# Holding GpSimd's row scatters to two in flight in a mixture-of-experts kernel

## The chip, the cores and the metric

The kernel runs on one core of one Trainium2 chip. The metric is the device time of one execution in microseconds (us). The kernel before has a median of 2128.3 us over three runs (2127.93 to 2131.94). The engines are called TensorE (matmuls, PE in the profile), VectorE (DVE), ScalarE (ACT), GpSimd (POOL) and SyncE (SP); SyncE and GpSimd issue DMA transfers from their instruction queues.

## The reference

The input is 8 x 1024 tokens of 128 features. Two layers follow each other, each an attention and a mixture of experts on a layer norm, each added to its input. What the change touches is the first layer's experts:

```python
logits = x @ gate_w.T                      # 14 experts
probs = jax.nn.softmax(logits, axis=-1)
top2_p, top2_i = jax.lax.top_k(probs, 2)
w = top2_p / jnp.maximum(top2_p.sum(-1, keepdims=True), 1e-10)
hh = jax.nn.gelu(jnp.einsum('nd,edf->nef', x, w1) + b1, approximate=False)
all_out = jnp.einsum('nef,efd->ned', hh, w2) + b2
moe_out = w[:, 0:1] * out0 + w[:, 1:2] * out1   # the rows of all_out that top2_i names
result = jnp.clip(x + moe_out, -100.0, 100.0)
```

The kernel does not compute all 14 experts for all tokens. It sorts the tokens by expert and computes each token for its two experts only.

## The kernel before, in words

The program is a row of stages, each a block of five instruction streams, one per engine, that all meet at the stage's end: projections, attention (until about 970 us), the routing of the first experts (`route2`, about 975 to 1112 us), the experts (`experts`, to about 1313 us), a second, linear attention (`linear`), the routing of the second experts (`capacity`) and those experts (`experts` again, other sizes). `wait_ge(sem, v)` holds an engine's stream until the semaphore has the value v; a DMA adds 16 to its semaphore when all of it has landed. `apart(eng, sem, v, passed)` is a wait that stands on an instruction of its own, line 74, ahead of whatever follows.

**Routing.** The 8192 tokens are 64 tiles of 128, and 8 batches of 8 tiles (`KT` = `ST` = 8). Per batch TensorE projects the attention's output, VectorE adds it and takes the moments, ScalarE normalises into `XN`, TensorE gives the gate logits, and VectorE finds each token's two experts and its place in each of their regions. The places of a batch are in `SLOT` with line 1200. GpSimd then scatters: `scatter_rows` (line 964) is one indirect DMA that writes the 128 rows (512 bytes each, 64 KB) of one tile of `XN` to the rows of `xs`, in device memory, that `SLOT` names for choice k (0 or 1). A batch has 16 scatters. GpSimd does five batches in the routing stage (`SOONER` = 5, 80 scatters, one wait by `apart` ahead of each batch), adding to `rows_out[b % 2]`, and waits for all of them before it leaves the stage. SyncE meanwhile loads the attention's output and writes zeros behind the regions (lines 1025, 953 and 960), ScalarE some of the zeros; VectorE works out the table of blocks at the end. At the stage's end (line 972) each engine's queue drains, GpSimd signals the others, and the next stage begins.

**Experts.** The rows of `xs` are worked on in 78 blocks of 256. The table puts blocks first that the first five batches fill by themselves: at least `SURE` = 27 of them, blocks 0 to 26. SyncE loads block j + 4 (`load`, lines 1352 and 1353, into one of four buffers `e_xb`) once TensorE has turned block j, and then stores the result of block j - 1 (line 1375). TensorE turns a block with two matmuls (line 1301), multiplies by w1 (line 1308), ScalarE applies the gelu (line 1329), TensorE multiplies by w2 (line 1316), VectorE adds the bias (line 1349) and copies weights for the block three ahead (line 1366). GpSimd, at the same time, issues the other 48 scatters, of batches 5 to 7, onto `late_out`. SyncE waits for all 48 between the load of block 26 and that of block 27. It is the only one to wait for them.

The other indirect DMAs of GpSimd that the text refers to are the gather of `ln_rows` in `linear` (line 1605, with the multiplication of line 1613 behind it) and the scatter of `out` in the last stage (line 1372), which waits for `e_y` of line 1346 by `apart`; there each scatter is also waited for, two blocks later.

Of the kernel before, what the change touches and what calls it, by code (L numbers as in the profile page):

```python
# [28 lines left out]
B, T, D = 8, 1024, 128  # L29
NTOK = B * T  # L30
TILES = NTOK // P
# [6 lines left out]
KT = T // P  # L38
# [32 lines left out]
def apart(eng, sem, value, passed):  # L71

    eng.wait_ge(sem, value)
    eng.sem_inc(passed, 1)  # L74
# [805 lines left out]
SOONER = 5  # L880
# [82 lines left out]
def scatter_rows(pool, xs, SLOT, XN, t, k):  # L963
    return pool.indirect_dma_start(xs[:, :], bass.IndirectOffsetOnAxis(ap=SLOT[:, 2 * t + k:2 * t + k + 1], axis=0),  # L964
                                   XN[:, t * D:(t + 1) * D], None)


def route2(nc, c, X, XN, GATE, SLOT, MARKS, JUMPS, tabs, o0, xs, wo, wg, oT):
# [3 lines left out]
    with ExitStack() as ctx:  # L972
# [8 lines left out]
        ST = KT  # L981
# [25 lines left out]
        rows_out = [sem(f"rows_out{i}") for i in range(2)]  # L1007
# [10 lines left out]
        @block.sync  # L1018
        def _(sp):
            for n in range(2, GROUPS):  # L1020
                b, i = n // 2, n % 2
                if n >= 4:
                    apart(sp, y_d, n - 3, passed)
                for cc in range(2):
                    sp.dma_start(oT[n % 4][:, cc, :], o0[b * H0 + cc * 4:b * H0 + cc * 4 + 4, :, i * GT:(i + 1) * GT]
                                 .rearrange("h d t -> (h d) t")).then_inc(oT_in[n % 4], 16)
            sp.wait_ge(zeros_d, 1)
            zero_surplus(sp, xs, lambda n: zeros[:, :, :], E0, surplus_of(2, E0), surplus_out)
            sp.wait_ge(tabs_d, 1 + TAIL_STEPS)
            zero_tails(sp, xs, lambda e: zeros[:, :, :], tabs, range(0, E0 // 2), E0, tails_out[0])  # L1030
            sp.wait_ge(surplus_out, surplus_of(2, E0) * 16)
            sp.wait_ge(tails_out[0], E0 // 2 * 16)
# [214 lines left out]
        @block.gpsimd  # L1247
        def _(pool):
            for b in range(SOONER):
                apart(pool, slot_d, b + 1, passed)  # L1250
                for t in range(b * ST, (b + 1) * ST):
                    for k in range(2):
                        scatter_rows(pool, xs, SLOT, XN, t, k).then_inc(rows_out[b % 2], 16)
            for i in range(2):
                pool.wait_ge(rows_out[i], len(range(i, SOONER, 2)) * ST * 2 * 16)


def experts(nc, c, name, odd, E, F, act_fn, tabs, blocks, surplus, weights, xs, ys, named, rest=None):
# [4 lines left out]
    with ExitStack() as ctx:  # L1263
# [27 lines left out]
        late_out, moved_d = [sem(f"late_out{i}") for i in range(2)], sem("moved")  # L1291
# [59 lines left out]
        def load(sp, j, s, q):  # L1351
            row = sp.value_load(tabs["row"][0:1, bass.ds(j, 1)], min_val=0, max_val=E * REGION + surplus * BT - BT)  # L1352
            sp.dma_start(xb[s][:, :, :], xs[bass.ds(row, BT), :].rearrange("(p t) d -> p t d", p=P)).then_inc(rows_in[s], 16)  # L1353

        def turned(sp, j, s, q):
            apart(sp, pxT_d, j + 1, passed)

        def used(sp, j, s, q):
            apart(sp, y_d, Y0 + j + 1, passed)
# [8 lines left out]
        def store(eng, j, s, q):  # L1368
            if named:
                apart(eng, y_d, Y0 + j + 1, passed)  # L1370
                for t in range(NT):
                    eng.indirect_dma_start(ys[:, :], bass.IndirectOffsetOnAxis(ap=row_of[s][:, t:t + 1], axis=0),  # L1372
                                           y[s][:, t, :], None, bounds_check=NTOK - 1, oob_is_err=False).then_inc(y_out[s], 16)
            else:
                eng.dma_start(ys[bass.ds(j * BT, BT), :].rearrange("(p t) d -> p t d", p=P), y[s][:, :, :]).then_inc(y_out[s], 16)

        def stored(eng, j, s, q):

            apart(eng, y_out[s], (q + 1) * (16 * NT if named else 16), sent)

        def steps(eng, first, end, *parts):


            def step(r, k):
                for offset, part in parts:
                    m = k + offset
                    part(eng, r * AHEAD + m, m % AHEAD, r + m // AHEAD)

            rounds = (end - first) // AHEAD
            with eng.Fori(0, rounds) as r:  # L1390
                for k in range(first, first + AHEAD):
                    step(r, k)
            for k in range(first + rounds * AHEAD, end):
                step(0, k)

        @block.sync
        def _(sp):
            for s in range(AHEAD):
                load(sp, s, s, 0)
            if named:  # L1400
                steps(sp, 0, blocks - AHEAD, (0, used), (AHEAD, load))
            else:
                turned(sp, 0, 0, 0)
                load(sp, AHEAD, 0, 1)
                whole = SURE - AHEAD
                steps(sp, 1, whole, (0, turned), (AHEAD, load), (-1, used), (-1, store))
                for i in range(2):
                    sp.wait_ge(late_out[i], len(range(i, B - SOONER, 2)) * KT * 2 * 16)
                steps(sp, whole, blocks - AHEAD, (0, turned), (AHEAD, load), (-1, used), (-1, store))
                for j in range(blocks - AHEAD - 1, blocks):  # L1410
                    used(sp, j, j % AHEAD, j // AHEAD)
                    store(sp, j, j % AHEAD, j // AHEAD)

        @block.gpsimd
        def _(pool):
            if named:
                pool.sem_inc(sent, SENT0)
                store(pool, 0, 0, 0)
                store(pool, 1, 1, 0)
                steps(pool, 2, blocks, (0, store), (-2, stored))  # L1420
                for j in (blocks - 2, blocks - 1):
                    stored(pool, j, j % AHEAD, j // AHEAD)
            else:
                for t in range(SOONER * KT, TILES):
                    for k in range(2):
                        scatter_rows(pool, xs, rest[0], rest[1], t, k).then_inc(late_out[(t // KT - SOONER) % 2], 16)
                for s in range(AHEAD):
                    pool.wait_ge(y_out[s], 1 + len(range(s, blocks, AHEAD)) * 16)

# [850 lines left out]
```

## Time and profile before

| what | value |
|---|---|
| median of three runs | 2128.3 us (2127.93 to 2131.94) |
| the profiled execution, its own time | 2124.24 us |
| its span, first to last instruction | 2122.5 us |
| mean granted TensorE clock | 0.892 of full speed |
| busy, share of the span | PE 79%, DVE 69%, POOL 66%, ACT 55% |
| routing stage | about 975 to 1112 us |
| first experts' stage | about 1112 to 1313 us |

All rows come from one profiled execution. In a timeline each row is an instruction or a run of equal ones: start in us from the span's start, busy us, engine, line, operation, what it writes <- what it reads, and in brackets how long the engine had been idle and what ended that. An engine's name with a q is its instruction queue. A row `xs<-XN,SLOT` is a scatter: its busy time is GpSimd's, and the data land later. In a table of waits each row is who waited for whom: us in total, times, longest.

### The profile page before, as it was taken

Reading aid. Unit: us, or ns where it says so; the run is one execution under the profiler, and the core shown is the slowest. Engines: PE = TensorE matmul, PEld = TensorE weight load, DVE = VectorE, ACT = ScalarE, POOL = GpSimd, SP = SyncE. Lnnn points to the kernel's source line nnn. Section 1 sums busy time; section 2 is a strip of 40 time slices with the busy share of each in tenths; the row PEclk is TensorE's granted clock in tenths of the full one; section 3 lists DMA queues with packets and bytes.
Section 4 is the critical chain, followed back from the end, with each engine's and each line's share of the span. In section 5 each row is a group of like instructions: output and inputs, shape, how many; then the busy total and the mean of one; then the engine's idle time right before and its main releaser. Section 6 shows DMA issues by size and latency. Waiting matters only on the chain. (4 is left out here: it accounts for less than half of the span.)

```text
span 2122.5 us, 58099 instructions
## 1 busy us (share of the span) xinstructions
PE 1669.2 (79%) x18607; PEld 1177.7 (55%) x18607; DVE 1457.4 (69%) x3766; ACT 1173.0 (55%) x2283; POOL 1391.4 (66%) x1072
## 2 busy tenths in 40 slices
PE   7978999999999999997828885477777775101997
PEld 3434766677766777766827775244444443001997
DVE  5757888888888888864745663478887885710553
ACT  4635888888888888884604442244444443031443
POOL 0005999999999999993767101788888873064565
PEclk9987999999999999998759998789998997555999
DMA  4763222222222222223424334100000000132332
GB/s 150 250 200 111 63 69 67 63 68 72 64 67 72 63 69 70 65 66 117 135 77 150 118 108 150 42 21 20 20 20 19 19 13 14 32 131 87 94 103 62
DMA packets 158127, 169.76 MB, mean 80 GB/s; under 512 B 39521, under 2 KB 124392, under 8 KB 157960
## 3 DMA queue, kind: packets, MB, share of 16 engines
q1 hardware_dynamic: 143128, 137.02, 21.4%
q0 software_dynamic: 13824, 29.43, 4.4%
q8 instruction: 125, 2.05, 0.4%
q10 hardware_dynamic: 1008, 0.92, 0.1%
q14 instruction: 42, 0.34, 0.1%
HBM read 93.57 MB, written 73.97 MB: 79 GB/s over the span
## 5 line engine op out<-in xcount | busy, mean ns | idle before, releaser
L776 DVE TENSOR_REDUCE halfmax<-p_m 128x1 f32<-128x512 f32 x1024 | 634.5, 677 | 125.8 <-PE p_m L644 125.4
L763 ACT ACTIVATE probs<-p_s,ESCALE 128x512 f32<-128x512 f32 x1024 | 636.0, 690 | 26.8 <-PE p_s L674 13.8
L674 PE MATMUL p_s<-qa,ka 98*32 98x512 f16 x4096 | 494.7, 383 | 11.5 <-DMA qa<-max_lo 8.4
L644 PE MATMUL p_m<-ka,qa 96*32 96x512 f16 x4096 | 481.3, 390 | 12.8 <-DMA vh<-v 11.9
L593 POOL TENSOR_TENSOR sum_p<-sum_p,probs 128x1024 f32<-128x1024 f32 x192 | 456.4, 2377 | 11.0
L681 PE MATMUL p_o<-probs,vh 128*32 128x256 f32 x4096 | 364.0, 380 | 0.3 <-ACT probs L763 0.3
L1694 PE MATMUL ln_p_cum<-ln_kv,c_tri 128*128 128x512 f32 (+1 forms) x384 | 164.0, 570 | 91.2 <-POOL ln_kv L1638 91.2
L1329 ACT ACTIVATE e_h<-e_p_h,e_w 128x256 f32<-128x256 f32 x316 | 127.2, 474 | 191.4 <-PE e_p_h L1308 190.5
L644 PEld LDWEIGHTS p_m<-ka,qa 96*32 96x32 f16 x4096 | 157.3, 97 | 116.3 <-DVE halfmax L776 31.5
L674 PEld LDWEIGHTS p_s<-qa,ka 98*32 98x32 f16 x4096 | 170.8, 96 | 86.2 <-DMA qa<-max_lo 13.1
L681 PEld LDWEIGHTS p_o<-probs,vh 128*32 128x32 f32 x4096 | 184.7, 111 | 47.4 <-issue 1.3
L593 POOL TENSOR_TENSOR sum_p<-probs 128x1024 f32<-128x1024 f32 x64 | 152.3, 2380 | 70.5 <-ACT probs L763 70.5
L1366 DVE COPY e_w<-WALL 128x642 f32 (+1 forms) x118 | 69.5, 590 | 172.0 <-DMA ys<-e_y 87.3
L1308 PE MATMUL e_p_h<-e_xT,e_w 128*128 128x256 f32 x632 | 165.4, 396 | 20.0 <-DVE e_xT L1323 18.5
L1694 PEld LDWEIGHTS ln_p_cum<-ln_kv,c_tri 128*128 128x128 f32 x384 | 76.6, 213 | 186.9 <-issue 158.8
L964 POOL DMA_INDIRECT xs<-XN,SLOT x128 | 128.0, 1000 | 79.6 <-issue 38.1
L1316 PE MATMUL e_p_y<-e_w,e_h 128*128 128x128 f32 x1264 | 163.1, 277 | 1.6 <-ACT e_h L1329 1.5
L1605 POOL DMA_INDIRECT ln_rows<-ys,ln_slot x128 | 124.5, 973 | 46.3 <-issue 25.0
L1301 PE MATMUL e_p_xT<-c_ident,e_xb 128*128 128x128 f32 x236 | 46.7, 281 | 137.4 <-DMA e_xb<-xs 137.4
L1316 PEld LDWEIGHTS e_p_y<-e_w,e_h 128*128 128x128 f32 x1264 | 151.7, 193 | 5.0 <-issue 3.9
L1372 POOL DMA_INDIRECT out<-e_y,e_row_of x80 | 91.9, 1149 | 79.0 <-DVE e_y L1346 66.8
L1308 PEld LDWEIGHTS e_p_h<-e_xT,e_w 128*128 128x128 f32 x632 | 114.4, 196 | 38.7 <-issue 24.0
(317 smaller groups left out, 2746.5 us busy)
## 6 DMA issues: line engine op xcount, KB each, us to landing
e_xb<-xs SPq DMA_DIRECT2D x40, 257.0 KB, 2.7
e_xb<-xs SPq DMA_DIRECT2D x78, 128.0 KB, 2.0
ys<-e_y SPq DMA_DIRECT2D x78, 128.0 KB, 1.9
v<-pj_v SPq DMA_DIRECT2D x8, 1024.0 KB, 4.9
qa<-q SPq DMA_DIRECT2D x64, 128.0 KB, 2.6
ka<-k SPq DMA_DIRECT2D x64, 128.0 KB, 2.7
vh<-v SPq DMA_DIRECT2D x64, 128.0 KB, 2.3
o<-ot SPq DMA_DIRECT2D x64, 128.0 KB
```

The costliest lines, as they stand in the source:

```text
L593: nc.gpsimd.tensor_tensor(sum_p[s % 2][:, :], (sum_p[s % 2] if n else probs[0])[:, :], probs[k][:, :], ALU.add).then_inc(sum_p_d, 1)
L644: mm = nc.tensor.matmul(max_bank(s, n)[j * DH0:(j + 1) * DH0, :], qa[s][0:KA, (n // 2) * P + j * DH0:(n // 2) * P + (j + 1) * DH0], ka[s][ ...
L674: mm = nc.tensor.matmul(score_bank(s, k, h)[j * DH0:(j + 1) * DH0, :], ka[s][:, cols], qa[s][:, q], start=True, stop=True, tile_position=( ...
L681: mm = nc.tensor.matmul(p_o[s % 2][j * DH0:(j + 1) * DH0, col, :], lhs, rhs[:, j * Q:(j + 1) * Q], start=start, stop=stop, skip_group_chec ...
L763: nc.scalar.activation(probs[k][:, h * HALF:(h + 1) * HALF], score_bank(s, k, h)[:, :], ACT.Exp, scale=ESCALE[:, 0:1]).then_inc(probs_d, 1)
L776: nc.vector.reduce_max(halfmax[s % 2][:, n // 2, n % 2:n % 2 + 1], max_bank(s, n)[:, :], AX.X).then_inc(max_read, 1)
L964: return pool.indirect_dma_start(xs[:, :], bass.IndirectOffsetOnAxis(ap=SLOT[:, 2 * t + k:2 * t + k + 1], axis=0), XN[:, t * D:(t + 1) * D ...
L1308: mm = nc.tensor.matmul(p_h[s % 2][:, f, :], w1[s][:, f * P:(f + 1) * P], xT[s % 2][:, :], start=True, stop=True)
L1316: mm = nc.tensor.matmul(p_y[s % 2][:, t * P:(t + 1) * P], h[s % 2][:, f, t * P:(t + 1) * P], w2[s][:, f, :], start=(f == 0), stop=(f == NF ...
L1329: last = nc.scalar.activation(h[s % 2][:, f, :], p_h[s % 2][:, f, :], act_fn, bias=b1[s][:, f:f + 1])
L1605: pool.indirect_dma_start(rows[i][:, n, :], None, ys[:, :], bass.IndirectOffsetOnAxis(ap=slot[i][:, n:n + 1], axis=0)).then_inc(rows_in[i] ...
L1694: mm = nc.tensor.matmul(p_cum[:, a, 0:z], c["tri"][:, :], kv[t % 2][:, a * 512:a * 512 + z], start=True, stop=True)
```

## The change

In both stages the wait by batch stays, and each scatter but the first two of the stage now also waits for the one two in front of it. Scatters of choice 0 count on one semaphore and those of choice 1 on the other. They alternate, so that at most two are in flight. What is waited for at the end of either stage is the same set of scatters as before, counted in the new way.

```diff
@@ route2, GpSimd
                 for t in range(b * ST, (b + 1) * ST):
                     for k in range(2):
-                        scatter_rows(pool, xs, SLOT, XN, t, k).then_inc(rows_out[b % 2], 16)
-            for i in range(2):
-                pool.wait_ge(rows_out[i], len(range(i, SOONER, 2)) * ST * 2 * 16)
+                        if t:
+                            pool.wait_ge(rows_out[k], t * 16)
+                        scatter_rows(pool, xs, SLOT, XN, t, k).then_inc(rows_out[k], 16)
+            for k in range(2):
+                pool.wait_ge(rows_out[k], SOONER * ST * 16)
@@ experts, SyncE
-                for i in range(2):
-                    sp.wait_ge(late_out[i], len(range(i, B - SOONER, 2)) * KT * 2 * 16)
+                for k in range(2):
+                    sp.wait_ge(late_out[k], (TILES - SOONER * KT) * 16)
@@ experts, GpSimd
                 for t in range(SOONER * KT, TILES):
                     for k in range(2):
-                        scatter_rows(pool, xs, rest[0], rest[1], t, k).then_inc(late_out[(t // KT - SOONER) % 2], 16)
+                        if t > SOONER * KT:
+                            pool.wait_ge(late_out[k], (t - SOONER * KT) * 16)
+                        scatter_rows(pool, xs, rest[0], rest[1], t, k).then_inc(late_out[k], 16)
```

## Rows read from the trace of the kernel before

**Rows 1.** The page: its first line, and part 4, the chain that ended last

```profile
span 2122.5 us, 58099 instructions
...
PE 7%; DMA 0%; POOL 0%; issue 0%; DVE 0%; SPq 0%; POOLq 0%; DVEq 0%
```

**Rows 2.** Table of waits, GpSimd (engine line <- releaser: us in total, times, longest)

```profile
POOL xs L964 <- issue: 38.1, 125, 0.3
```

**Rows 3.** Timeline of GpSimd, 999 to 1178 us (start, us, instruction, [idle before])

```profile
999.61 1.15 POOL L964 DMA_INDIRECT xs<-XN,SLOT  x1 [31.79 <-DVE SLOT L1200]
...
1002.33 0.96 POOL L964 DMA_INDIRECT xs<-XN,SLOT  x1 [0.30 <-issue]
...
1102.46 0.96 POOL L964 DMA_INDIRECT xs<-XN,SLOT  x1 [0.30 <-issue]
...
1112.81 1.05 POOL L964 DMA_INDIRECT xs<-XN,SLOT  x1 [9.39 <-DMA xs<-XN,SLOT]
...
1174.45 0.96 POOL L964 DMA_INDIRECT xs<-XN,SLOT  x1 [0.31 <-issue]
```

**Rows 4.** Line 972, the end of the routing stage, every engine's queue

```profile
L972 ACTq DRAIN  x1: 14/14/14, 1088.6 to 1088.6; - x1
...
L972 DVEq DRAIN  x1: 24/24/24, 1096.1 to 1096.1; - x1
L972 POOLq COMPARE_BRANCH  x1: 43/43/43, 1104.7 to 1104.7; - x1
L972 POOLq DRAIN  x1: 6601/6601/6601, 1104.9 to 1104.9; - x1
```

**Rows 5.** Table of waits, SyncE's queue, 1112 to 1310 us

```profile
SPq L1390 <- DMA xs<-XN,SLOT: 1.6, 1, 1.6
```

**Rows 6.** DMA from 1101 to 1105 us, in 40 slices of 0.1 us

```profile
GB/s 0 0 0 0 287 328 41 0 0 0 0 0 0 0 0 0 0 410 246 0 0 0 0 0 0 0 0 0 0 41 492 123 0 0 0 0 0 0 0 0
```

**Rows 7.** DMA issues (instruction xcount, KB each, median us to landing)

```profile
e_xb<-xs SPq DMA_DIRECT2D x78, 128.0 KB, 2.0
...
out<-e_y,e_row_of POOLq DMA_INDIRECT x80, 2.3
```

**Rows 8.** Timeline at three late waits: near 998, 1331 and 1997 us

```profile
998.47 0.17 DVE L1200 CAST SLOT<-t_slotf 128x16 int32<-128x16 f32 x1
...
1331.11 1.90 POOL L1613 TENSOR_TENSOR ln_rows<-ln_rows,GATE 128x1024 f32<-128x1024 f32 x1 [4.57 <-DMA ln_rows<-ys,ln_slot]
...
1996.23 0.42 DVE L1346 TENSOR_TENSOR e_y<-e_p_y,e_y 128x256 f32<-128x256 f32 x1 [1.03 <-PE e_p_y L1316]
...
1997.53 1.37 POOL L1372 DMA_INDIRECT out<-e_y,e_row_of  x1 [1.11 <-DVE e_y L1346]
```

**Rows 9.** Line 1372, 1996.5 to 1997.6 us (xcount: ns min/median/max, first and last start)

```profile
L1372 POOLq MOVE  x2: 29/29/29, 1996.8 to 1997.3; - x2
```

**Rows 10.** Busy time by stretch, 1003 to 1038 and 1308 to 1330 us

```profile
core 0: us, PE busy (x) PEld busy (x) DVE busy (x) ACT busy (x) POOL busy (x), PEclk, DMA share, GB/s
1003.00:1038.00 35.00, 34.28 (x250) 33.58 (x249) 27.51 (x182) 24.62 (x52) 26.47 (x29) 0.82 0.61 194
1308.00:1330.00 22.00, 0.00 (x0) 0.00 (x0) 0.18 (x2) 0.00 (x0) 9.57 (x17) 0.52 0.72 255
```

**Rows 11.** Line 1390, 1170 to 1180 us: SyncE's queue behind its wait

```profile
L1390 SPq MOVE  x1: 29/29/29, 1177.0 to 1177.0; - x1
```

**Rows 12.** Timeline of SyncE's queue, 1178 to 1180 us

```profile
1178.00 0.33 SPq L1353 DMA_DIRECT2D e_xb<-xs  x1
...
1179.99 0.33 SPq L1353 DMA_DIRECT2D e_xb<-xs  x1
```

**Rows 13.** Line 1301, 1174 to 1187 us (xcount: ns min/median/max, first and last start)

```profile
L1301 PE MATMUL e_p_xT<-c_ident,e_xb x10: 272/273/273, 1175.3 to 1186.1; 128*128 128x128 f32 x10
```

**Rows 14.** Line 1263, the ends of both experts' stages, GpSimd's queue

```profile
L1263 POOLq DRAIN  x2: 3979/5283/6587, 1309.0 to 2115.4; - x2
```

## The prediction

> **What bounds the kernel now.** Start at the page: one execution spans 2122.5 us [rows 1]; by the table of times the program took 2124.24 us around it, and the three timed runs have a median of 2128.3, some 4 us more. I work out a difference on the profiled execution and add it to the median. 0.2%, or 4.3 us, is about what a measurement of this kernel can tell from no change. The chain that ended last reaches back only into the last expert stage, whose share is that stage's TensorE work [rows 1]. It says nothing of this change; the stretch in which line 964 runs has to be read by itself.
>
> The second view is the table of waits of GpSimd. Its 128 scatters wait for next to nothing: 125 of them start 0.30 us after the one before (38.1 us in all, put down to issue) [rows 2]. The timeline of GpSimd gives the rhythm: the scatter at 1002.33 is busy for 0.96 behind a gap of 0.30, so a start per 1.26 us. The 80th and last of the routing stage starts at 1102.46, 102.85 us after the first at 999.61; the 48 of the experts' stage run from 1112.81 to 1174.45, 61.64 us [rows 3].
>
> The third view is the end of the routing stage, line 972. ScalarE reaches it at 1088.6 and VectorE at 1096.1. GpSimd reaches its last wait at 1104.7, drains for 6.6 us from 1104.9, and issues the next stage's first scatter at 1112.81 [rows 3, 4]. The stage ends when GpSimd ends, 8.6 us behind the next engine. Each microsecond that the scatters lose before it is a microsecond of the kernel.
>
> The experts' stage is another matter. SyncE waits for the late scatters once, and that wait was 1.6 us [rows 5]. TensorE reads blocks that are loaded ahead, so a delay there first eats slack.
>
> **What the change does, step by step.** It removes no scatter and adds no data. It adds a wait in front of every scatter but the first two of either stage. As scatters alternate between two semaphores, the wait is for the scatter two in front. What stands behind the waiting instruction on GpSimd is only more scatters, then the end of the stage.
>
> The price is a round trip. Two scatters now take at least (start to landing) + (landing to next start), and they take 2 x 1.263 = 2.53 us today.
>
> *Start to landing.* The last scatter starts at 1102.46, its packets are on the DMA engines until 1104.2 (the last burst, up to the 32nd slice of 0.1 us) [rows 6], and the wait behind it is passed at 1104.7 [rows 4]: 2.26 us. The similar scatters of `out` have a median of 2.3 [rows 7].
>
> *Landing to next start.* No scatter of before waits for a landing that is late, so this is bounded by other rows. VectorE's `e_y` ends at 1996.65 and the scatter behind it starts at 1997.53, 0.88 later; `SLOT` ends at 998.64, GpSimd starts at 999.61, 0.97 [rows 3, 8]. Those waits stand on an instruction of their own ahead of the scatter. The new wait needs none. After that instruction the scatter itself still costs the queue about 0.5 us: GpSimd's two register moves, one ahead of each scatter of a pair, stand at 1996.8 and 1997.3, and the first scatter starts 0.23 behind the second move [rows 8, 9]. So it is 0.73 to 0.97 if the wait is met before the queue handles the scatter, and 0.23 to 0.30 if the scatter is handled first and then only held (the 0.30 is the gap between two scatters). I take 0.80, near the rows of the same instruction, less the separate one.
>
> *The routing stage.* 2.26 + 0.80 = 3.06 us a pair against 2.53, 0.53 more. 78 scatters wait, 39 pairs: +20.7. This is the quiet price. From 1003 to 1038 the DMA engines are 61% busy with loads and zero fills too [rows 10]. Today late landings cost nothing there. In a stretch of 72% a gather was waited for until 4.57 us after its end, some 5.5 from its start [rows 8, 10]; it had seven others ahead of it, which no scatter has any more. Between 0 and 1.2 us more per landing I take 0.5: 35 us / 3.56 = 9.8 pairs x 0.5 = +4.9. Sum for the stage: +26. GpSimd then ends 34 us behind VectorE, so nothing covers it. The drain stays.
>
> *The experts' stage.* 46 scatters wait, 23 pairs at 3.06 plus one 1.3 make 71.7 against 61.64. SyncE was let through 2.5 us behind the start of the last scatter rather than 2.26 (1177.0 against 1174.45) [rows 3, 11], so 0.2 more for each pair: 76.3, about +14 at the landing. Now the slack. SyncE's block load at 1178.00 is the first behind the wait, block 27 (SURE), and TensorE's turn of block 23 released it. TensorE turns a block with two matmuls of line 1301; the ten from 1175.3 to 1186.1 are blocks 23 to 27, so block 27 is read from about 1186.0 [rows 12, 13]. A load lands in 2.0 us [rows 7], so it could have been issued at 1184.0: 6.0 us of slack. 14 - 6 = +8. Once it flows again SyncE issues a load every 2.0 us (1178.00, 1179.99) and TensorE takes 10.7 / 4 = 2.7 us a block here [rows 12, 13]: no more is lost, but TensorE has no spare pace to win the 8 us back. The stores queued behind the same wait come 0.6 us after their load and are needed later still.
>
> Total: 20.7 + 4.9 + 8 = **+34 us**: 2158 on the profiled execution, **2162** against the median.
>
> **A rule against it.** The rows say 2.26 us from start to landing. The Trainium skill, page "DMA: Bandwidth & Descriptors", section "Anatomy of one DMA — SWDGE (gpsimd) path", puts such a DMA at 2.0 us plus bytes / 436e3, here 2.15, and the trace agrees within 0.1. The Trainium skill's page "Perfetto Trace Analysis", section "DMA Instruction — SWDGE (GPSIMD)", has the instruction decoded first, then waiting in a queue for its semaphores. By that rule the half microsecond of handling lies ahead of the wait; no trace of before shows that. What such an order would make of the time is rival B, 2134, against 2162.
>
> **The rivals.**
>
> *A, the forecast: the queue handles the scatter after the wait.* Chance 0.58. For it: both rows of a scatter behind a late wait. With 0.75, no contention and 12 us late it is 39 x 0.48 + 6 = +25 (2153); with 0.90 and 1.2 us more in the busy stretch 39 x 0.63 + 10 + 11 = +45 (2173). Its own range is 2150 to 2174.
>
> *B, the wait only holds a scatter that is ready.* Then a pair needs 2.26 + 0.25 = 2.51 us, just under 2.53: the quiet price is nothing. Left is the busy stretch: 35 / 3.0 = 11.7 pairs x 0.5 = +6, and some 2 to 3 us in the experts' stage that go into the slack of 6. **2134**, between 2128 and 2140. Against it: no row shows so short a start behind a late wait. Chance 0.36, of which 0.11 within 0.2%.
>
> *C, faster.* The drains: 6.6 us at line 972 after 80 scatters, 3.98 after 48 (line 1263, the shorter of two) [rows 4, 14], 0.083 us a scatter both times. If it is bookkeeping for scatters that nobody has waited for, waiting as they go takes it away: up to 6.6 + 4.0 = -10.6, 2118. It decides only where the new waits cost less than that, so on top of B. Against it: the last stage waits for its 80 scatters as it goes, and its drain, the longer one of line 1263, is 6.59 all the same [rows 14]. Chance 0.03.
>
> The last 0.03 is worse contention than A's. That the change doesn't hold two in flight I leave out: the counts in the diff are exact.
>
> **How the numbers follow.** The likeliest case gives 2162. For 8 times in 10 the range goes from B's middle to near A's top: 2133 to 2172. Faster 0.03; same 0.11, from B; slower 0.86, from A, the rest of B and the last 0.03.
>
> **What would show it.** In the profile after, line 964's waits should name its own DMA some 120 times. A: starts 1.5 us apart on the mean in the quiet stretch from 1045 to 1080, the last of the routing 129 us behind the first, SyncE's wait in the experts' stage some 15 us, and a hole of about 8 us in TensorE before block 27. B: 1.26 to 1.3 in quiet stretches, gaps only in the busy one, no hole in TensorE. C: a drain at line 972 well under 6.6. I am wrong if the pair time is neither 2.5 nor 3.1 in quiet stretches, or if the experts' stage absorbs far more or less than 6 us.

## The result and the profile after

The changed kernel takes 2141.87 us (median of 9 runs, 2139.99 to 2146.87), the kernel before 2127.92 on the same chips (10 runs, 2122.18 to 2131.94). The ratio is 1.0069, 95% interval 1.0057 to 1.0081: 12 to 17 us slower, 13.95 by the medians, where +34 was forecast. The profiled execution took 2142.0 us, with the same instructions in a span 17.7 us longer. One of the ten runs of twice_zeros_old below was slow (2283 us at a granted clock of 0.78, where the other nine had 0.88 to 0.90) and does not count in its ratio.

The first view is the page of the kernel after, its first line and part 4, beside [rows 1]:

```profile
span 2140.2 us, 58099 instructions
...
PE 7%; DMA 0%; POOL 0%; issue 0%; DVE 0%; SPq 0%; POOLq 0%; DVEq 0%
```

The chain of work says as little of this change as it did before. The table of waits of GpSimd, kernel after (engine line <- releaser: us in total, times, longest), answers to [rows 2]:

```profile
POOL xs L964 <- DMA xs<-XN,SLOT: 59.1, 103, 9.4
...
POOL xs L964 <- issue: 7.3, 24, 0.3
```

103 scatters now name a landing in front of them, but most of them waited for 0.30 us only, which is the gap that stood before every scatter anyway. The sum has to be read against that gap. In the routing stage alone it is 33.3 us (69 times) and 3.1 (10 times) for 79 gaps: 12.4 us above 79 x 0.304. The 9.4 is the first scatter of the next stage, as before [rows 3]. The timeline of GpSimd, kernel after, shows where the 12.4 us are (start, us, instruction, [idle before]); the same instructions as in [rows 3] are among them:

```profile
1001.32 1.15 POOL L964 DMA_INDIRECT xs<-XN,SLOT  x1 [32.05 <-DVE SLOT L1200]
...
1009.39 0.96 POOL L964 DMA_INDIRECT xs<-XN,SLOT  x1 [1.87 <-DMA xs<-XN,SLOT]
...
1036.29 0.96 POOL L964 DMA_INDIRECT xs<-XN,SLOT  x1 [3.06 <-DMA xs<-XN,SLOT]
...
1043.28 0.95 POOL L964 DMA_INDIRECT xs<-XN,SLOT  x1 [0.30 <-DMA xs<-XN,SLOT]
1044.54 0.95 POOL L964 DMA_INDIRECT xs<-XN,SLOT  x1 [0.30 <-DMA xs<-XN,SLOT]
1045.80 0.96 POOL L964 DMA_INDIRECT xs<-XN,SLOT  x1 [0.30 <-DMA xs<-XN,SLOT]
...
1085.88 2.84 POOL L964 DMA_INDIRECT xs<-XN,SLOT  x1 [0.96 <-DMA xs<-XN,SLOT]
...
1090.47 3.20 POOL L964 DMA_INDIRECT xs<-XN,SLOT  x1 [0.47 <-DMA xs<-XN,SLOT]
...
1117.96 0.96 POOL L964 DMA_INDIRECT xs<-XN,SLOT  x1 [0.30 <-DMA xs<-XN,SLOT]
1128.37 1.04 POOL L964 DMA_INDIRECT xs<-XN,SLOT  x1 [9.45 <-DMA xs<-XN,SLOT]
...
1195.59 1.26 POOL L964 DMA_INDIRECT xs<-XN,SLOT  x1 [0.30 <-DMA xs<-XN,SLOT]
```

In the quiet stretch a scatter starts every 1.26 us, as before. The time goes in gaps of 0.5 to 3.1 us, most of them in the first 40 us of the stage, and in two scatters that were themselves long. From first to last the stage's scatters take 116.64 us (1117.96 - 1001.32) where they took 102.85: +13.8. The late ones take 67.22 against 61.64: +5.6.

The busy time of the stretch of [rows 10], kernel after (us, busy us and count of PE, PEld, DVE, ACT, POOL, then granted clock, DMA share, GB/s): 21 scatters start where 29 did, beside the same loads and fills.

```profile
1003.00:1038.00 35.00, 34.28 (x242) 33.58 (x242) 26.61 (x183) 23.93 (x49) 19.28 (x21) 0.79 0.56 171
```

Line 972 of the kernel after, beside [rows 4]:

```profile
L972 DVEq DRAIN  x1: 24/24/24, 1097.7 to 1097.7; - x1
L972 POOLq COMPARE_BRANCH  x1: 43/43/43, 1120.3 to 1120.3; - x1
L972 POOLq DRAIN  x1: 6601/6601/6601, 1120.4 to 1120.4; - x1
```

GpSimd still ends the stage, now 22.6 us behind VectorE rather than 8.6. The drain is the same 6.6 us. The wait in front of it is passed at 1120.3, 15.6 later than before; 1.7 of these are older than the change, since the first scatter already stood 1.7 later. The other 13.9 are the change's in the routing stage of this one execution. That the whole difference of the medians is 13.95 is no proof that all of it arises here: the experiments below give the routing stage alone 11 us, with 7 to 15 as its interval.

In the experts' stage, SyncE's waits, its queue's timeline and TensorE's timeline, all of the kernel after:

```profile
SPq L1410 <- DMA xs<-XN,SLOT: 7.2, 1, 7.2
```

```profile
1199.24 0.33 SPq L1355 DMA_DIRECT2D e_xb<-xs  x1
...
1201.23 0.33 SPq L1355 DMA_DIRECT2D e_xb<-xs  x1
```

```profile
1201.32 0.44 PE L1303 MATMUL e_p_xT<-c_ident,e_xb 128*128 128x128 f32 x2 [1.54 <-DMA e_xb<-xs]
```

SyncE's wait grew by the 5.6 us of the late scatters, from 1.6 to 7.2 [rows 5]. The load of block 27 is issued at 1199.24 and read at 1201.32, and TensorE stood for 1.54 us: a hole, but a small one. The stage as a whole, from GpSimd's first scatter to its first instruction in the next stage, is 204.2 us against 200.7. The experiments say how much of that is the change's.

### The profile page after: what moved, and what is told of

The parts are those of the page before. It is cut to its first block and busy times, and to the rows that moved or that the text cites. A ratio compares the mean times of both kernels' runs of the same rounds, so it can differ in the third digit from the quotient of the medians.

```text
span 2140.2 us, 58099 instructions
## 1 busy us (share of the span) xinstructions
PE 1676.5 (78%) x18607; PEld 1184.8 (55%) x18607; DVE 1457.7 (68%) x3766; ACT 1173.5 (55%) x2283; POOL 1392.9 (65%) x1072
## 5 line engine op out<-in xcount | busy, mean ns | idle before, releaser
L1698 PE MATMUL ln_p_cum<-ln_kv,c_tri 128*128 128x512 f32 (+1 forms) x384 | 169.7, 587 | 88.8 <-POOL ln_kv L1642 88.8
L674 PEld LDWEIGHTS p_s<-qa,ka 98*32 98x32 f16 x4096 | 171.9, 96 | 86.0 <-DMA qa<-max_lo 13.7
```

What stands on the lines that cost most here:

```text
L674: mm = nc.tensor.matmul(score_bank(s, k, h)[j * DH0:(j + 1) * DH0, :], ka[s][:, cols], qa[s][:, q], start=True, stop=True, tile_position=( ...
L1698: mm = nc.tensor.matmul(p_cum[:, a, 0:z], c["tri"][:, :], kv[t % 2][:, a * 512:a * 512 + z], start=True, stop=True)
```

## The experiments

Two theories stood once the result was in. **Held-ready**: the queue handles a scatter ahead of its wait and only holds it, so a quiet pair costs nothing, and all of the loss is landings that are late beside other transfers, plus longer scatters near 1085 to 1092. **Round trip**: each pair pays a handling of some 0.5 us after its wait, as the forecast had it, and something else hides part of it. The figures of all runs first (us; the median of before is that beside the kernel after, and 2126.16 to 2128.18 beside the others; the ratio is to the kernel before on the same chip; the 80 scatters of the routing stage and the 48 late ones, from the first start to the last, are from the profiled execution; "none" means that SyncE did not have to wait):

| kernel | median | ratio (95%) | 80 scatters | 48 late | SyncE's wait |
|---|---|---|---|---|---|
| before | 2127.92 | 1 | 102.85 | 61.64 | 1.6 |
| after | 2141.87 | 1.0069 (1.0057 to 1.0081) | 116.64 | 67.22 | 7.2 |
| routing_only | 2139.23 | 1.0051 (1.0032 to 1.0071) | 114.16 | 61.95 | none |
| experts_only | 2127.37 | 0.9996 (0.9984 to 1.0007) | 102.75 | 66.96 | 7.1 |
| separate_wait | 2170.13 | 1.0201 (1.0180 to 1.0223) | 134.93 | 78.00 | 15.3 |
| one_in_flight | 2287.14 (1 run) | | 209.08 | 122.92 | 62.6 |
| three_in_flight | 2132.06 | 1.0019 (1.0003 to 1.0034) | 106.83 | 61.41 | 1.8 |
| four_in_flight | 2128.00 | 1.0006 (0.9987 to 1.0025) | 103.86 | 60.57 | none |
| twice_zeros_old | 2125.89 | 0.9989 (0.9976 to 1.0003) | 102.20 | 61.43 | 1.6 |
| twice_zeros_new | 2142.82 | 1.0068 (1.0044 to 1.0093) | 117.92 | 66.90 | 5.6 |
| late_zeros_new | 2141.11 | 1.0068 (1.0045 to 1.0091) | 113.60 | 66.12 | 4.3 |
| twice_loads_old | 2127.74 | 1.0008 (0.9992 to 1.0024) | 102.72 | 61.71 | 1.7 |
| twice_loads_new | 2148.10 | 1.0108 (1.0076 to 1.0141) | 122.77 | 68.03 | 7.2 |

### One stage alone: routing_only, experts_only

routing_only has the change in `route2` and the old lines in `experts`; experts_only is the other way round:

```diff
 # routing_only, experts
-                        if t > SOONER * KT:
-                            pool.wait_ge(late_out[k], (t - SOONER * KT) * 16)
-                        scatter_rows(pool, xs, rest[0], rest[1], t, k).then_inc(late_out[k], 16)
+                        scatter_rows(pool, xs, rest[0], rest[1], t, k).then_inc(late_out[(t // KT - SOONER) % 2], 16)
 # experts_only, route2
-                        if t:
-                            pool.wait_ge(rows_out[k], t * 16)
-                        scatter_rows(pool, xs, SLOT, XN, t, k).then_inc(rows_out[k], 16)
+                        scatter_rows(pool, xs, SLOT, XN, t, k).then_inc(rows_out[b % 2], 16)
```

> Only the routing stage's scatters wait for the one two in front; the experts' stage is as before. Theory 'late landings' (a waiting scatter is ready and is only held, so only landings that DMA traffic delays cost time): the routing stage's scatters take 116 to 118 us from first to last as with the whole change, and the kernel is 13 to 14 us slower than before, nearly all of the change's 14. Rival 'both parts share it': 9 to 11 us slower, with the rest in the experts' stage. SyncE's wait in the experts' stage is 1.6 us again under both.

> Only the experts' stage's scatters wait. Theory 'late landings': SyncE's wait for the 48 scatters grows from 1.6 to about 7 us, TensorE has a hole of 1.5 us before block 27 and runs at the lower clock for a few us after it, 3.4 us slower in all at the most; between 1 and 3.5 us slower, which three rounds may not tell from nothing. Rival (the forecast's slack of 6.0 us was right): nothing at all, no hole in TensorE.

By the medians the routing part costs 11.05 us (7 to 15 by the interval), and its 80 scatters took 11.3 longer. The same code in the kernel after took 13.8 longer: two executions of the same lines differ by 2.5 us here. The expectation, 116 to 118 us for the scatters and 13 to 14 us in all, was missed low on both counts, and SyncE's wait in the experts' stage was gone rather than 1.6. The experts' part costs -0.8 us, with an interval from -3.4 to +1.5. That is no cost that can be seen, though the profile does show the hole. The two parts add up to some 10 us where the whole change measured 14; the intervals are wide enough to cover the difference, and no run says where it lies. SyncE's waits and TensorE's timeline, experts_only:

```profile
SPq L1408 <- DMA xs<-XN,SLOT: 7.1, 1, 7.1
```

```profile
1183.80 0.44 PE L1301 MATMUL e_p_xT<-c_ident,e_xb 128*128 128x128 f32 x2 [1.50 <-DMA e_xb<-xs]
```

The wait grew by 5.5 us and TensorE idled for 1.50, so some 4 us were covered. Why the 1.5 can't be found in the total, the busy times of the whole stage show, first of the kernel before, then of experts_only, then of routing_only, which has no such wait (columns as above; the clock is the first number behind POOL's):

```profile
1112.80:1313.50 200.70, 171.61 (x1092) 148.96 (x1092) 115.29 (x268) 88.80 (x175) 48.28 (x48) 0.96 0.38 118
```

```profile
1111.10:1318.40 207.30, 176.02 (x1092) 152.75 (x1092) 115.41 (x268) 88.95 (x175) 48.15 (x49) 0.94 0.36 114
```

```profile
1125.90:1330.80 204.90, 175.91 (x1092) 152.62 (x1092) 115.31 (x268) 89.05 (x175) 48.57 (x49) 0.94 0.36 116
```

The same 1092 matmuls take 171.6 to 176.0 us with the granted clock, in a stage of 201 to 207 us. The stage of routing_only is 4 us longer than that of before with the very same scatters. So the 3.4 us that the kernel after shows there can't be laid to the change. Nor do these rows show that the hole is free: at the same granted clock of 0.94 and the same 176 us of matmuls, the stage of experts_only is 2.4 us longer than that of routing_only.

### Where the wait stands: separate_wait

The kernel after, with each new wait on an instruction of its own (`apart`) ahead of the scatter:

```diff
                         if t:
-                            pool.wait_ge(rows_out[k], t * 16)
+                            apart(pool, rows_out[k], t * 16, passed)
                         scatter_rows(pool, xs, SLOT, XN, t, k).then_inc(rows_out[k], 16)
@@ likewise in experts
-                            pool.wait_ge(late_out[k], (t - SOONER * KT) * 16)
+                            apart(pool, late_out[k], (t - SOONER * KT) * 16, passed)
```

> The whole change, but each wait stands on an instruction of its own ahead of its scatter (as the other waits of GpSimd's scatters do). Theory 'handled ahead of the wait': now the half microsecond of handling lies behind the wait, so a pair takes 2.23 + 0.85 to 0.9 = 3.1 us in quiet stretches, the routing stage's scatters 135 to 142 us from first to last, the experts' 78 to 84, the kernel 30 to 40 us slower than before (16 to 26 slower than the change). Rival 'the separate instruction costs only its own 0.1 us': a pair takes 2.6 to 2.7 us, 4 to 8 us slower than the change.

It measured +42 us, 28 of them on top of the kernel after, a little more than the 30 to 40 and 16 to 26 that were expected. GpSimd's timeline in its quiet stretch:

```profile
1109.05 0.96 POOL L964 DMA_INDIRECT xs<-XN,SLOT  x1 [0.30 <-issue]
1110.82 0.96 POOL L964 DMA_INDIRECT xs<-XN,SLOT  x1 [0.82 <-DMA xs<-XN,SLOT]
1112.09 0.95 POOL L964 DMA_INDIRECT xs<-XN,SLOT  x1 [0.30 <-issue]
1113.86 0.96 POOL L964 DMA_INDIRECT xs<-XN,SLOT  x1 [0.82 <-DMA xs<-XN,SLOT]
```

A pair takes 3.04 us (1113.86 - 1110.82). This is the forecast's 3.06, almost to the digit, and it is what the change does not do: with the wait on the scatter a pair takes 2.52 (1045.80 - 1043.28). The two kernels differ in where the wait stands and in the instruction that then carries it. That instruction, line 74, is not what costs the time. Its record behind the landing, just ahead of the scatter at 1110.82:

```profile
L74 POOLq EVENT_SEMAPHORE  x1: 17/17/17, 1110.0 to 1110.0; - x1
```

It takes 17 ns and stands at 1110.0, which is when the scatter of 1107.78 lands; the next scatter starts 0.8 us behind it. So the half microsecond is the scatter's handling by the queue, and it lies ahead of the wait that the scatter itself carries. The round trip theory falls. TensorE's timeline of separate_wait also shows the hole that was forecast for the experts' stage:

```profile
1226.18 0.69 PE L1303 MATMUL e_p_xT<-c_ident,e_xb 128*128 128x128 f32 x2 [9.67 <-DMA e_xb<-xs]
```

### How many in flight: one_in_flight, three_in_flight, four_in_flight

The wait is for the scatter N in front, over N semaphores in rotation (N = 4 shown; `late_out` and the waits at the stages' ends likewise):

```diff
-                        if t:
-                            pool.wait_ge(rows_out[k], t * 16)
-                        scatter_rows(pool, xs, SLOT, XN, t, k).then_inc(rows_out[k], 16)
+                        n = 2 * t + k
+                        if n >= 4:
+                            pool.wait_ge(rows_out[n % 4], n // 4 * 16)
+                        scatter_rows(pool, xs, SLOT, XN, t, k).then_inc(rows_out[n % 4], 16)
```

> One semaphore per stage, each scatter waits for the one directly in front. Theory 'late landings, ready and held': a scatter takes 2.23 + 0.30 = 2.53 us in quiet stretches and more in busy ones, where its landing shows the traffic without another scatter in front of it: 79 x 2.53 = 200 us plus 15 to 30 from first to last in the routing stage (before 102.85), the experts' stage's 119 plus 5 to 12. Kernel slower by 110 to 130 us for the routing stage and 50 to 65 for the experts' stage. Rival (handled after the wait, 0.8 from landing to start): 3.03 us each, 240 us and more for the routing stage.

> Three semaphores, each scatter waits for the one three in front. Three issues take 3.79 us, a landing and the start behind it 2.49 in quiet stretches, so only landings over 3.5 us cost anything; the changed kernel had 8 of 80 such in the routing stage, up to 5.0. Theory 'late landings': the waits of the routing stage add 2 to 5 us instead of 12, the kernel is 2 to 5 us slower than before. Rival (it is the number of waits): 12 to 14 us slower.

> Both stages with four semaphores, each scatter waiting for the one four in front. Theory 'late landings': four scatters are issued in 5.05 us, and only one or two landings of the changed kernel took longer than 4.8, so the waits cost at most 1 us: the time of before within 0.2%. Rival (a wait on the instruction costs something in itself, some 0.1 us for each of 122): 12 us slower, as much as with two in flight.

GpSimd's timeline, one_in_flight, in a quiet stretch:

```profile
1130.09 0.96 POOL L964 DMA_INDIRECT xs<-XN,SLOT  x1 [1.54 <-DMA xs<-XN,SLOT]
1132.57 0.96 POOL L964 DMA_INDIRECT xs<-XN,SLOT  x1 [1.53 <-DMA xs<-XN,SLOT]
1135.07 0.96 POOL L964 DMA_INDIRECT xs<-XN,SLOT  x1 [1.53 <-DMA xs<-XN,SLOT]
```

Here every scatter waits for the one in front and nothing hides it, so the round trip is read off directly: 2.48 to 2.50 us. The expectation was a little higher (2.53 us, and 215 us or more for the 80 scatters where 209.08 were measured). The trace has a landing 2.22 us behind its start, which leaves 0.27 from landing to next start. Two in flight need 2.49 us for two scatters and are given 2.53. It fits, with 0.04 us to spare: in quiet any landing that is later by more than that delays GpSimd.

The waits of GpSimd, first of three_in_flight, then of four_in_flight (9.5 us of each is again the first scatter of the next stage):

```profile
POOL xs L964 <- DMA xs<-XN,SLOT: 17.0, 13, 9.5
```

```profile
POOL xs L964 <- DMA xs<-XN,SLOT: 10.9, 3, 9.5
```

With three in flight a landing may take 1.26 us longer before it is waited for, and 12 waits of 7.5 us together are left, 3.9 above 0.30 each; the 80 scatters take 4.0 us longer than in the kernel before. With four it is 2 waits of 1.4 us, 1.0 us for the 80, and the time can't be told from that of before. Both came out as their expectations had it (for three in flight 2 to 5 us; by the ratio it is 4, with 1 to 7 as the interval). The number of scatters and their data are the same in all three, and the number of waits nearly so, so the rival by which each wait costs something in itself (12 us or more in either kernel) falls. What costs time is landings that come later than the depth allows for.

### What makes the landings late: twice_zeros, late_zeros_new, twice_loads

Beside the scatters run SyncE's zero fills (line 953) and its loads of the attention's output (line 1025). Each was doubled, in the old scheme and in the new, with copies that go to spare memory and are used by nothing. The second fills are like the first. The second copies of the loads are not quite: the kernel's own loads go from device memory to the chip's SBUF, the copies from device memory to device memory. In late_zeros_new the fills start only once the sixth batch's places are known, near 1053 us:

```diff
 # twice_zeros_old, twice_zeros_new
+            for n in range(surplus_of(2, E0)):
+                sp.dma_start(spare[n * BT:(n + 1) * BT, :].rearrange("(p t) d -> p t d", p=P), zeros[:, :, :]).then_inc(surplus_out, 16)
 # late_zeros_new
             sp.wait_ge(zeros_d, 1)
+            apart(sp, slot_d, 6, passed)
             zero_surplus(sp, xs, lambda n: zeros[:, :, :], E0, surplus_of(2, E0), surplus_out)
 # twice_loads_old, twice_loads_new
+                for cc in range(2):
+                    sp.dma_start(spare[n, cc], o0[b * H0 + cc * 4:b * H0 + cc * 4 + 4, :, i * GT:(i + 1) * GT]
+                                 .rearrange("h d t -> (h d) t")).then_inc(spare_out, 16)
```

> The kernel before, with SyncE's 14 zero fills of 128 KB in the routing stage issued a second time, to spare memory that nobody reads. Theory 'late landings are off the path here': landings are later for another 8 to 10 us, nothing waits for them, the last scatter starts at the same time: within 0.2% of before. Rival (traffic slows GpSimd's own issue): 2 us or more slower.

> The changed kernel with the same second set of zero fills. Theory 'late landings': the busy stretch is 8 to 10 us longer, in it a pair of scatters takes some 4 us instead of 2.53, so the routing stage ends 3 to 6 us later than in the changed kernel, 17 to 20 us slower than before in all. Rival (the traffic is not what delays the landings): the change's 14 us and no more.

> The changed kernel with SyncE's 14 zero fills held back until batch 5 has its places (about 1053 us instead of 1030), so that they meet the scatters alone, not behind the last loads. Theory 'a pair of loads ahead of the fills makes the long landings, the fills alone add 0.3 us each': waits in the first 41 us fall from 10 us to 7 or 8, the fills cost some 1 us where they now stand, the kernel is 1 to 2 us faster than the changed one, which three rounds may not tell from nothing. Rival (the fills delay as much as the loads): the same wait at another place, 3 us or more behind 1053.

> The kernel before with the same second copies. Theory 'late landings are off the path here': the last scatter of the routing stage starts 102 to 104 us after the first, the kernel within 0.2% of before. Rival (the copies slow the stage's loads, and so VectorE, GpSimd or the end): 2 us or more slower; then only the difference of the two kernels with copies counts, and it should be 19 us or more rather than 14.

> The changed kernel; behind each of SyncE's pairs of loads of the attention's output (256 KB each, 14 pairs in the routing stage) the same pair is copied once more to spare memory that nobody reads. In the changed kernel the scatters' waits run over where such a pair is on the DMA engines (6.7 us in the first 32 us) and hardly more for the fills. Theory 'loads delay the landings': the busy stretches get twice as long, the waits in the first 41 us of the routing scatters grow from 10 us to 15 to 22, the kernel is 5 to 12 us slower than the changed one. Rival (other things, as the code and table loads, delay them): within 2 us of the changed kernel.

Twice the transfers change nothing in the old scheme (102.20 and 102.72 us for the 80 scatters against 102.85). The pairs are compared in the new one, by GpSimd's idle time above 0.30 a scatter, worked out from the rows of its timeline, by us behind the stage's first scatter:

| kernel | 0 to 32 | 32 to 41 | 41 to 79 | 79 to 95 |
|---|---|---|---|---|
| before | 0 | 0 | 0 | 0 |
| after | 6.7 | 3.5 | 1.3 | 0.8 |
| twice_zeros_new | 7.0 | 3.9 | 2.0 | 0.5 |
| late_zeros_new | 6.8 | 0.9 | 2.4 | 1.0 |
| twice_loads_new | 12.8 | 4.7 | 1.8 | 1.0 |

The expectation for twice_zeros_new was missed. Twice the fills cost the new scheme about 1 us, not several. Late fills take 2.6 us out of the stretch from 32 to 41, where they had stood, give some 1.2 back later, as expected, and leave the median where it was. The loads matter more. In the kernel after the first fill is issued at 1029.96, when 5.4 us of the waits had already been paid, beside loads and before any fill. SyncE's timeline, kernel after:

```profile
1029.96 8.28 SPq L953 DMA_DIRECT2D xs<-r_zeros  x14
```

With twice as many loads the first 32 us lose 12.8 us rather than 6.7 and the 80 scatters take 122.77 us, 6.1 more than in the kernel after; the ratio, 1.0108, is higher too, though the two intervals just overlap. The expectation, 15 to 22 us of waits in the first 41 us, was met with 17.5. How long the scatters take to land, by the view of line 964's instructions from 1001 to 1034 us, first the kernel after, then twice_loads_new:

```profile
DMA to landing us min/median/max: 2.2/2.6/5.2
```

```profile
DMA to landing us min/median/max: 2.2/4.3/5.5
```

From 1045 to 1075 us both have a median of 2.2. So most of the price of the change is set by landings beside the loads, as far as copies that also write to device memory can stand for loads. Why loads hold a scatter up more than fills do, no run here tells: they differ in direction, in size (256 KB against 128 KB a transfer) and in when they come. That stays open.

The last part of the 13.8 us isn't a wait. VectorE's timeline of the kernel after has, beside the two long scatters at 1085.88 and 1090.47:

```profile
1085.47 2.43 DVE L919 TENSOR_TENSOR r_tab_ge<-c_iota,r_tab_upto 128x2184 f32<-128x2184 f32 x1
...
1090.40 2.43 DVE L922 TENSOR_TENSOR r_tab_ge<-r_tab_ge,r_tab_over 128x2184 f32<-128x2184 f32 x1
```

The kernel before has two long scatters beside these operations too. GpSimd's timeline, kernel before:

```profile
1084.86 2.26 POOL L964 DMA_INDIRECT xs<-XN,SLOT  x1 [0.30 <-issue]
...
1089.94 2.11 POOL L964 DMA_INDIRECT xs<-XN,SLOT  x1 [0.30 <-issue]
```

They were 2.26 and 2.11 us, and are 2.84 and 3.20. These two lose 1.7 us more than before. No experiment was made on that; the wait may only have moved their starts to a worse place against VectorE's operations. In routing_only the long scatters cost hardly more than in the kernel before (2.7 us above 0.96 each, against 2.5), and its 80 scatters are 2.5 us shorter than the kernel after's. So in the new scheme this part comes and goes: it is 4.1 us in the kernel after, 4.5 in twice_zeros_new, 2.6 in late_zeros_new and twice_loads_new, and 2.2 to 2.5 in the kernel before and in every run whose routing stage has no wait or lets three or four fly.

## Why the prediction was wrong in size

The sign, the place and the range held. The range did so because it joined two mechanisms: the measured 2142 lies between the times given for rival B (up to 2140) and those given for the forecast's own mechanism (from 2150). The sum was +34 for a measured +14. Not only its size was off: the forecast's mechanism for the quiet stretch, which made up 20.7 of the 34, is not the one that the runs show. This is where it failed, step by step.

**Start to landing, 2.26 us: right.** The traces have 2.22 in quiet. The estimate from the Trainium skill's page "DMA: Bandwidth & Descriptors", section "Anatomy of one DMA — SWDGE (gpsimd) path", was 2.15, and the trace bears it out within 0.1.

**Landing to next start, 0.80 us: this step failed.** It is 0.27, the lower of the two bounds given. The bounds were right and the choice between them was not. The rows nearest to it showed a wait on an instruction of its own [rows 8, 9], and I subtracted that instruction but kept the scatter's handling behind the wait. separate_wait shows that 0.80 belongs to that form alone (0.82 us idle, 0.8 from the separate instruction to the scatter, +42 us in the total). A wait that the scatter carries is met after the handling. The Trainium skill's page "Perfetto Trace Analysis", section "DMA Instruction — SWDGE (GPSIMD)", states that order, and I put it into rival B with 0.36: the runs bear it out, so B's mechanism should have been the forecast.

**The quiet price, +20.7 us: 0.** It follows from the step before. A quiet pair takes 2.52 us, and takes it with or without the wait.

**The busy stretch, +4.9 us: 13.8 measured.** The place was right. The size was off for two reasons. I took 0.5 us more per landing, where the median landing was 0.4 late but the latest 3 us. A mean over some ten pairs doesn't hold for waits that only lateness can make, never earliness repay: the few latest landings carry the sum. And late landings went on behind 1038, to 1095, where I had counted none (some 2.6 of the 12.4 us of waits). The two long scatters add 1.7 and [rows 3] had not been searched for them.

**The experts' stage, +8 us: not to be told from 0.** At the landing +14 was forecast (the terms given, 76.3 less 61.64, make it 14.7) and 5.6 came, for the same reason as in the routing. The slack was 6.0 us by my count and is 4.0. I took the turn at 1175.3 for block 23's, as if it had released the load at 1178.00 [rows 12, 13]. But that load had stood behind the scatters, not behind a turn; block 23 had been turned before, and every block after it was numbered one too low. The kernel after settles it. Its hole at 1201.32 is at the first turn behind a wait of 1.81 us for `e_xT`, and the timeline of TensorE, kernel before, has that turn too:

```profile
1183.10 1.10 PE L1308 MATMUL e_p_h<-e_xT,e_w 128*128 128x256 f32 x4 [1.81 <-DVE e_xT L1323]
1184.04 0.38 PE L1301 MATMUL e_p_xT<-c_ident,e_xb 128*128 128x128 f32 x2
```

A load of 2.0 us for 1184.04 could go at 1182.0, 4.0 us behind 1178.00. With that slack three kernels come out: SyncE's wait grew by 5.6, 5.5 and 13.7 us (kernel after, experts_only, separate_wait), less 4.0 is 1.6, 1.5 and 9.7, and the holes are 1.54, 1.50 and 9.67. The slack's arithmetic was right and its size wrong. The hole of 1.5 us is lost in how much this stage varies from run to run.

**Rival B, 2134**, had the mechanism; its contention was too small by 8 us, and it wrongly had no hole in TensorE, since it used the same slack of 6. **Rival C falls**: the drain is 6601 ns in the kernel after too. No kernel here was faster than the one before by more than its interval.

## What to carry to other kernels

Before a wait is priced, ask which instruction carries it: on GpSimd's DMA itself it was met after the queue's work on that DMA, on an instruction of its own ahead of it it was met before, and here that was 28 us of 2128. Compare the round trip (start, landing, next start) with what the permitted number in flight takes to issue. If it fits only just, as 2.49 in 2.53 here, the quiet time is free and every late landing is paid in full: one more in flight brought the ratio from 1.0069 to 1.0019, two more to 1.0006, no different from 1. Price contention by the latest landings of the busy stretch and not by their mean.

## What was not expected of the hardware

- The drain of GpSimd's queue behind the routing stage's 80 scatters takes 6.6 us in every kernel run here, whether they were waited for one by one, with one to four in flight, or all together at the end.
- TensorE's granted clock stood at 1.00 (its 2.4 GHz) from 1196 to 1201 us of the kernel after, and at 0.60 from 1201 to 1205, a mix of its levels of 1.2 and 2.4 GHz (0.50, which is 1.2 GHz, from 1203 on), behind the idle stretches of 1.81 and 1.54 us, as the busy times of the two stretches show. In the kernel before, with the 1.81 alone, the clock was 1.00 from 1184 to 1188. A group of eight matmuls at line 1318 took 1.74 us there, against 1.06 for eight at line 1316 before:

```profile
1196.00:1201.00 5.00, 1.97 (x12) 1.36 (x11) 3.17 (x8) 1.16 (x3) 0.84 (x1) 1.00 0.13 44
1201.00:1205.00 4.00, 3.68 (x15) 3.21 (x16) 1.35 (x3) 0.00 (x0) 0.00 (x0) 0.60 0.43 139
```

- A scatter of GpSimd that starts beside one of VectorE's operations over 2184 columns is busy for 1.7 to 3.2 us instead of 0.96 in the runs here, and only some are. It isn't known what picks them.
